# A fused image and graph kernel: which engine rectifies and squares the Gram, where the segment sums live, and how the last stage's buffers are dealt out

### What is the reference?

```
# 1. for each of 32 images (64 channels, 48*48 = 2304 pixels)
xn = xf / nrm                                     # unit pixel vectors
s   = relu(einsum('bcp,bcq->bpq', xn, xn)) ** 2   # the Gram, rectified, squared
g   = einsum('oc,bcp->bop', Wc, xf) + bc
x   = x + einsum('bpq,bcq->bcp', s, g)
# 2. graph attention over edges sorted by target: softmax per target node
e_max = segment_max(e, dst);  ee = exp(e - e_max[dst])
denom = segment_sum(ee, dst)
agg   = segment_sum(h[src] * ee/denom[dst], dst)
# 3. top 2 of 4 experts by the layer norm of agg
for ei in range(4):
    out = out + g_ei * (gelu(x @ W1[ei] + b1[ei]) @ W2[ei] + b2[ei])
```

### What does the change do?

Three things are changed together. In the image stage VectorE now rectifies the Gram from PSUM in two of three steps, and ScalarE squares in all of them; ScalarE still rectifies in every third step. In the segment stage the decay factors `G0`, the sums `S` and the second half of the exponentials `FX` lie in PSUM, ScalarE writes `G0` itself by an exponential with a broadcast input, in place of an exponential and a broadcast copy on VectorE, and its exponential is split in two. In the combine stage the two PSUM buffers of `up` become one and the one of `gb` becomes two, `hg` has three buffers, and `down` runs two steps behind.

```diff
         X = ph("X", [P, 2, NH, CW])
-        FX = ph("FX", [P, 2, NH, CW])
-        G0 = ph("G0", [P, NH, NX + 1, CW + 1])
-        S = ph("S", [P, NH, NX + 1, CW + 1])
+        with ExitStack() as summing:
+            sums_ps = summing.enter_context(nc.psum_tensor("sumsP", [P, 2, 2048], F32))
+        scan_of = lambda k: sums_ps[:, k, 0:NC5 * (CW + 1)].rearrange("p (h e j) -> p h e j", h=NH, e=NX + 1)
+        G0, S = scan_of(0), scan_of(1)
+        FX = sums_ps[:, 1, 1664:1664 + NH * CW].rearrange("p (h j) -> p h j", h=NH)
...
-        hg = ph("hg", [HID, 2, 2, EW])
+        hg = ph("hg", [HID, 3, 2, EW])
-        up = [late.enter_context(nc.psum_tensor(f"up{i}", [P, 2, 512], F32)) for i in range(2)]
-        gb = late.enter_context(nc.psum_tensor("gb", [P, 2, 512], F32))
+        up = late.enter_context(nc.psum_tensor("up", [P, 2, 512], F32))
+        gb = [late.enter_context(nc.psum_tensor(f"gb{i}", [P, 2, 512], F32)) for i in range(2)]
... # TensorE, image stage
-                    at_least(pe, a_rel, STEPS * b + t - 1)
+                    if t % 3 == 2:
+                        pe.wait_ge(a_rel, by_act(STEPS) * b + by_act(t - 1))
+                    else:
+                        at_least(pe, v_rel, by_dve(STEPS) * b + (by_dve(t - 1) if t >= 2 else t - 1))
... # TensorE, combine
-                    if before or i >= 2:
-                        pe.wait_ge(a_hid, b * ESTEPS + i - 1)
+                    if before or i >= 1:
+                        pe.wait_ge(a_hid, b * ESTEPS + i)
-                        last = pe.matmul(up[i % 2][:, h, 0:EW], w1[rows_, k, :], ...)
+                        last = pe.matmul(up[:, h, 0:EW], w1[rows_, k, :], ...)
-                    if before or i >= 1:
-                        pe.wait_ge(v_hg, b * ESTEPS + i)
+                    if before or i >= 2:
+                        pe.wait_ge(v_hg, b * ESTEPS + i - 1)
-                        last = pe.matmul(gb[:, h, 0:EW], pick[:, k, :], ...)
+                        last = pe.matmul(gb[i % 2][:, h, 0:EW], pick[:, k, :], ...)
-                    if i:
-                        down(b, par, i - 1, not before)
+                    if i >= 2:
+                        down(b, par, i - 2, not before)
... # ScalarE, image stage
-                    act.wait_ge(pe_gram, STEPS * b + t + 1)
-                    act.activation(rel..., gram[(par + t) % 2][:, :, 0:w], ACT.Relu, scale=1.0 / SPLIT ** 2).then_inc(a_rel, 1)
-                    if t % 3 == 0:
-                        act.wait_ge(a_rel, STEPS * b + t + 1)
-                        act.activation(s2..., rel..., ACT.Square).then_inc(a_s2, 1)
+                    if t % 3 == 0:
+                        act.wait_ge(pe_gram, STEPS * b + t + 1)
+                        act.activation(rel..., gram[(par + t) % 2][:, :, 0:w], ACT.Relu, scale=1.0 / SPLIT ** 2).then_inc(a_rel, 1)
+                        act.wait_ge(a_rel, by_act(STEPS) * b + by_act(t + 1))
+                    else:
+                        act.wait_ge(v_rel, by_dve(STEPS) * b + by_dve(t + 1))
+                    act.activation(s2..., rel..., ACT.Square).then_inc(a_s2, 1)
... # ScalarE, segment stage
-                act.activation(FX (a h j), X (a h j), ACT.Exp).then_inc(a_exp, 1)
+                act.activation(FX, X[:, 1, :, :], ACT.Exp).then_inc(a_exp, 1)
+                act.activation(G0[:, :, :, 1:CW + 1], X[:, 0, :, :].unsqueeze(2).to_broadcast([P, NH, NX + 1, CW]), ACT.Exp).then_inc(a_decay, 1)
... # VectorE, image stage
-                        dve.wait_ge(a_rel, STEPS * b + t + 1)
-                        dve.tensor_tensor(s2..., rel..., rel..., ALU.mult).then_inc(v_s2, 1)
+                        dve.wait_ge(pe_gram, STEPS * b + t + 1)
+                        dve.tensor_scalar(rel..., gram[(par + t) % 2][:, :, 0:w],
+                                          0.0, 1.0 / SPLIT ** 2, ALU.max, ALU.mult).then_inc(v_rel, 1)
... # VectorE, segment stage
-                        dve.tensor_copy(G0[:, :, :, 1:CW + 1], FX[:, 0, :, :].unsqueeze(2).to_broadcast([P, NH, NX + 1, CW]))
-                        dve.tensor_copy(G1[:, :, NX, 1:CW + 1], FX[:, 1, :, :])
+                        dve.tensor_copy(G1[:, :, NX, 1:CW + 1], FX)
-                                                     FX[:, 1, h, :].unsqueeze(1).to_broadcast([P, NX, CW]), ALU.mult)
+                                                     FX[:, h, :].unsqueeze(1).to_broadcast([P, NX, CW]), ALU.mult)
-                        link(dve.tensor_tensor_scan(S (h e j), G0 (h e j), G1 (h e j), 0.0, ALU.mult, ALU.add))
+                        dve.wait_ge(a_decay, k + 1)
+                        link(dve.tensor_tensor_scan(sums_ps[:, 1, ...], sums_ps[:, 0, ...], G1 (h e j), 0.0, ALU.mult, ALU.add))
... # VectorE, combine
-                    if before or i >= 2:
-                        dve.wait_ge(pe_dn, b * ESTEPS + i - 1)
-                    dve.tensor_tensor(hg[:, i % 2, :, :], gb[:, :, 0:EW], hid[:, i % 2, :, :], ALU.mult).then_inc(v_hg, 1)
+                    if before or i >= 3:
+                        dve.wait_ge(pe_dn, b * ESTEPS + i - 2)
+                    dve.tensor_tensor(hg[:, i % 3, :, :], gb[i % 2][:, :, 0:EW], hid[:, i % 2, :, :], ALU.mult).then_inc(v_hg, 1)
```

More of the change, by code:

```diff
@@ L770, in flow @@
         a_rel = sem("a_rel")
+        v_rel = sem("v_rel")
         a_s2 = sem("a_s2")
-        v_s2 = sem("v_s2")
         pe_acc = sem("pe_acc")
@@ L809, in flow @@
         a_exp = sem("a_exp")
+        a_decay = sem("a_decay")
         v_rows = sem("v_rows")
@@ L1201, in values @@
                 w = CH[c][1]
-                pe.wait_ge(v_s2, by_dve(STEPS) * b + by_dve(u + 1))
-                pe.wait_ge(a_s2, by_act(STEPS) * b + by_act(u + 1))
+                pe.wait_ge(a_s2, STEPS * b + u + 1)
                 if k == 0:
@@ L1259, in _ @@
             pe.wait_ge(ew_in, 160)
-            pe.transpose(up[0][0:HID, 0, 0:NX], b1r[:, :], n.ident[0:NX, 0:NX]).then_inc(pe_b, 1)
+            pe.transpose(up[0:HID, 0, 0:NX], b1r[:, :], n.ident[0:NX, 0:NX]).then_inc(pe_b, 1)
             pe.wait_ge(v_set, 1)
@@ L1288, in down @@
                 for h in (0, 1):
-                    last = pe.matmul(bank[h * C:(h + 1) * C, 0:EW], w2[:, k, :], hg[:, (i + 0) % 2, h, :], start=False, stop=k == NX - 1)
+                    last = pe.matmul(bank[h * C:(h + 1) * C, 0:EW], w2[:, k, :], hg[:, i % 3, h, :], start=False, stop=k == NX - 1)
                 last.then_inc(pe_dn, 1)
@@ L1296, in combine @@
                         pe.wait_ge(tx_in[par], 32 * (nth + 1))
-                    if before or i >= 2:
-                        pe.wait_ge(a_hid, b * ESTEPS + i - 1)
+                    if before or i >= 1:
+                        pe.wait_ge(a_hid, b * ESTEPS + i)
                     for h in (0, 1):
                         rows_ = slice(h * C, (h + 1) * C)
-                        last = pe.matmul(up[i % 2][:, h, 0:EW], w1[rows_, k, :], tne[rows_, par, cp * EW:(cp + 1) * EW], start=True, stop=True)
+                        last = pe.matmul(up[:, h, 0:EW], w1[rows_, k, :], tne[rows_, par, cp * EW:(cp + 1) * EW], start=True, stop=True)
                     last.then_inc(pe_up, 1)
@@ L1304, in combine @@
                         pe.wait_ge(gl_in[par], 96 * (nth + 1))
-                    if before or i >= 1:
-                        pe.wait_ge(v_hg, b * ESTEPS + i)
+                    if before or i >= 2:
+                        pe.wait_ge(v_hg, b * ESTEPS + i - 1)
                     for h in (0, 1):
                         o = h * HALF + cp * EW
-                        last = pe.matmul(gb[:, h, 0:EW], pick[:, k, :], g[0:2 * NX, par, o:o + EW], start=True, stop=True)
+                        last = pe.matmul(gb[i % 2][:, h, 0:EW], pick[:, k, :], g[0:2 * NX, par, o:o + EW], start=True, stop=True)
                     last.then_inc(pe_gb, 1)
-                    if i:
-                        down(b, par, i - 1, not before)
+                    if i >= 2:
+                        down(b, par, i - 2, not before)
                     elif before:
-                        down(b - 1, 1 - par, ESTEPS - 1, False)
+                        down(b - 1, 1 - par, ESTEPS - 2 + i, False)
             mix(pe, combine)
-            down(B - 1, 1, ESTEPS - 1, False)
+            for i in (ESTEPS - 2, ESTEPS - 1):
+                down(B - 1, 1, i, False)
         @block.scalar
@@ L1390, in body @@
                     w = CH[t // PAIRS][1]
-                    act.wait_ge(pe_gram, STEPS * b + t + 1)
-                    if t % 3:
-                        at_least(act, v_s2, by_dve(STEPS) * b + by_dve(t - RELS + 1))
-                    else:
-                        at_least(act, a_s2, by_act(STEPS) * b + by_act(t - RELS + 1))
-                    act.activation(rel[:, t % RELS, 0:2 * w].rearrange("p (j x) -> p j x", j=2), gram[(par + t) % 2][:, :, 0:w], ACT.Relu,
-                                   scale=1.0 / SPLIT ** 2).then_inc(a_rel, 1)
-                    if t % 3 == 0:
```

(47 more changed lines are left out.)

### What did one profiled run look like?

The page is one execution under the profiler, slowest core; times in us unless marked ns, Lnnn a source line. Parts: engine busy times, 40 slices in busy tenths (PEclk is TensorE's granted clock), DMA queues, the critical chain, the costliest instruction groups (busy, mean ns, idle before and its releaser), DMA issues. The chain is left out here.

```text
span 9652.6 us, 67440 instructions
## 1 busy us (share of the span) xinstructions
PE 4375.9 (45%) x19408; PEld 1406.6 (15%) x19408; DVE 4179.0 (43%) x4795; ACT 2871.8 (30%) x3766; POOL 3390.0 (35%) x3444
## 2 busy tenths in 40 slices
PE   0011039991111111111169318999992003777777
PEld 0011013330000000000023102333330001111112
DVE  8999965550000000000035104555557973444445
ACT  0000057760000000000047206777772101333333
POOL 2000000007667666666620660000005875333331
PEclk9855569995555555555589659999996555666677
DMA  0000001011111111111110110110112331111111
GB/s 38 0 0 0 14 19 31 27 31 18 20 22 18 20 17 20 22 17 23 19 23 27 25 20 27 28 31 26 29 30 94 126 105 30 44 44 41 39 44 47
DMA packets 287256, 303.47 MB, mean 31 GB/s; under 512 B 178301, under 2 KB 242024, under 8 KB 286184
## 3 DMA queue, kind: packets, MB, share of 16 engines
q1 hardware_dynamic: 145848, 226.51, 7.7%
q0 software_dynamic: 107840, 72.05, 5.0%
q10 hardware_dynamic: 33280, 1.18, 0.2%
HBM read 139.76 MB, written 140.87 MB: 29 GB/s over the span
## 5 line engine op out<-in xcount | busy, mean ns | idle before, releaser
L1080 POOL DMA_INDIRECT rows<-htab_d,cidx x2624 | 2709.6, 1033 | 1069.6 <-issue 888.9
L1584 DVE TENSOR_TENSOR s<-rel 128x1024 f32<-128x1024 f32 (+1 forms) x960 | 1070.9, 1117 | 4183.3 <-issue 2257.8
L1396 ACT ACTIVATE rel<-gram 128x1024 f32<-128x1024 f32 (+1 forms) x1440 | 1344.9, 940 | 3687.3 <-remote 2561.7
L1228 PE MATMUL gram<-hl 128*128 128x512 f16 (+1 forms) x2880 | 1087.1, 382 | 1898.3 <-issue 1555.0
L1209 PE MATMUL acc<-s,gT 128*64 128x512 f32 (+1 forms) x5760 | 1572.0, 610 | 116.3 <-issue 116.1
L1229 PE MATMUL gram<-hl,lh 128*128 128x512 f16 (+1 forms) x2880 | 1076.9, 379 | 0.2 <-issue 0.2
L1093 POOL DMA_INDIRECT adh<-htab_d,heads x8 | 7.7, 961 | 2761.7 <-DMA htab_d<-hx 2759.0
L1823 DVE TENSOR_TENSOR hg<-gb,hid 128x768 f32<-128x768 f32 x384 | 367.4, 957 | 844.2 <-ACT hid L1464 560.6
L1228 PEld LDWEIGHTS gram<-hl 128*128 128x128 f16 x2880 | 288.9, 100 | 2959.1 <-issue 2337.7
L1464 ACT ACTIVATE hid<-up,b1t 128x768 f32<-128x768 f32 x384 | 343.5, 901 | 1055.9 <-PE up L1301 563.9
L1133 POOL DMA_INDIRECT R<-seg_d,nidx x576 | 548.6, 952 | 191.9 <-issue 168.2
(11 more groups left out here) (330 smaller groups left out, 3911.8 us busy)
## 6 DMA issues: line engine op xcount, KB each, us to landing
rows<-htab_d,cidx POOLq DMA_INDIRECT x2624
raw_d<-rows POOLq DMA_DIRECT2D x32, 984.0 KB
got<-raw_d SPq DMA_DIRECT2D x32, 984.0 KB
seg_d<-got SPq DMA_DIRECT2D x32, 984.0 KB, 3.9
lh<-hl SPq DMA_DIRECT2D x64, 288.0 KB
x_d<-x SPq DMA_DIRECT2D x32, 576.0 KB
tn_d<-tf SPq DMA_DIRECT2D x32, 576.0 KB
tne<-tn_d SPq DMA_DIRECT2D x32, 576.0 KB
```

What stands on the lines that cost most here:

```text
L1080: pool.indirect_dma_start(out=rows[:, c % 2, j, :], out_offset=None, in_=n.htab, in_offset=bass.IndirectOffsetOnAxis(ap=cidx[:, c % 2, j:j ...
L1228: pe.matmul(bank[:, j, 0:w], hl[:, par, pixels], hl[:, par, o:o + w], start=True, stop=False)
L1396: act.activation(rel[:, t % RELS, 0:2 * w].rearrange("p (j x) -> p j x", j=2), gram[(par + t) % 2][:, :, 0:w], ACT.Relu, scale=1.0 / SPLIT ...
L1584: dve.tensor_tensor(s2[:, t % SLOTS, 0:2 * w], rel[:, t % RELS, 0:2 * w], rel[:, t % RELS, 0:2 * w], ALU.mult).then_inc(v_s2, 1)
```

### How long did it take before?

| | |
|---|---|
| median of 3 runs | 9645.43 us (9619.39 to 9659.56) |
| the profiled execution | 9654.48 us, span 9652.6 us |
| PE busy | 4375.9 us, 45% |
| VectorE (DVE) busy | 4179.0 us, 43% |
| ScalarE (ACT) busy | 2871.8 us, 30% |
| GpSimd (POOL) busy | 3390.0 us, 35% |
| mean granted TensorE clock | 0.702 |

### Faster or slower?

Slower: a run takes 1.4% more time than it did.

The kernel after takes 9770.98 us (median of 6 runs, 9764.55 to 9784.16) against 9639.59 us before (6 runs): a ratio of 1.0139, 95% interval 1.0124 to 1.0153, or 131 us slower. The profiled execution took 9743.47 us, 27.5 us less than the median, with a span of 9741.7 us, 89 us longer than the profiled execution before; by stage it shows where most of the difference lies. The bounds are read from the trace: the image stage from the first image's store to the last, the segment stage from there to the start of the last of the 32 running sums, combine from its first Gelu to the end.

The account below looks back on a forecast made before the run. Limits taken: TensorE in undisturbed images, GpSimd's gathers in their stretch, VectorE's chain in the segment stage, TensorE with 411 us idle in combine. Gains 0 + 45 + 100 = 145 us, from 9645 to 9500 us; range 9310 to 9640 us.

Parts of the forecast that it names:

- Segment stage, forecast -45 us: Segment stage, VectorE's chain: broadcast copy (31.5 us) moves to ScalarE and the exponential wait (25.3 us) shrinks; about 45 us less.
- The first half: Segment stage: ScalarE's broadcast copy is hidden by 3.5 us of products, and only half the exponential must be ready; about 45 us.
- The second half: Segment stage: GpSimd's last 328 gathers, 623 us with idle time, end near the chain's end and may take back part.
- the gather stretch: Image stage: engines beside GpSimd's 1891 us are nearly idle; the stretch's length was expected to stay.
- Image stage, forecast 0 with a risk: Image stage: TensorE busy 1363 of 1430 us, so trading rectifying and squaring gains 0; VectorE may delay a Gram bank's release.
- The way to a slower result that the prediction gave: VectorE holds Gram banks, 5 us in some 28 images; single up buffer eats combine's gain: 9740 us; slower had chance 0.13.
- Combine, forecast -100 us: Combine: second gate bank and later down remove part of gb's 257.5 us wait for hg; 100 us, with somewhat better clock.

### Why was the prediction wrong?

The forecast was 9500 us, 145 us faster; measured was 9771 us, 131 us slower. The main cause is the segment stage, worth +95 us: with that stage alone put back the kernel took 9675.7 us. Moving the decay factors and the sums to PSUM took away the brake that VectorE had put on GpSimd's gathers; they then came every 1.34 us on the mean instead of every 1.91 us, and at that rate VectorE's dependent operations were released late, so that a chunk of 18 us took 28 to 40 us while they ran. With the gathers merely spaced to 1.75 us by idle fills, and everything in PSUM left as it was, the kernel took 9606.0 us, 165 us less.

- **Segment stage, forecast -45 us; +95 us. This is the step that failed.** It said: VectorE loses the broadcast copy and most of a wait, and GpSimd's last 328 gathers, 623 us with their idle time, end close to the chain's end and may take part of the gain back. The first half was right in kind and a little large: without gathers a chunk went from 18.0 to 16.9 us, about 35 us in 32 chunks. The second half took the gathers' time for a property of the gathers. The mean of 1576 ns was a mixture: 115 gathers took 0.94 to 1.1 us, 182 took 1.1 to 1.6, and 31, one in each chunk, took 4.6 to 5.4 us, held over the scan with its two SBUF inputs and the copy from SBUF behind it. After the change 299 of the 328 took under 1.1 us and none over 1.6. A sum that takes these operands out of SBUF has to give the gathers a new rate, and then ask what that rate does to their neighbours. The forecast did neither. With the gathers spaced to 1.75 us the stage took 613 us against 667 before, so the gain forecast for it (45 us) was there, and the gathers' rate turned it into a loss. A hint stood in the rows: in the gather stretch from 2170 to 4950 us every other engine was nearly idle, which was read as a fact of that stretch. That it, too, is an effect of gathers at full rate is likely but not shown, since no run spaced the gathers there.
- **What held the gathers.** A gather beside the scan and copy on SBUF took 5.44 us, those beside the scan with PSUM operands 0.94 us. The Trainium skill, "SBUF — State Buffer", section "SBUF: two separate sides", says that VectorE and GpSimd share one pair of SBUF ports under an exclusive lock, which VectorE takes in a two-port mode or, against a GpSimd operation that reads SBUF, with two SBUF inputs; it adds that a DMA issued from GpSimd cannot write its descriptors while VectorE runs in a two-port mode. The trace agrees in kind, and it shows gathers held by the scan, which has two inputs, as well. The Trainium skill, the same page, "A bandwidth-pool intuition that's wrong", has the blocked one go on about 115 ns after VectorE ends; here the gather ended 0.12 to 0.13 us after the copy.
- **Image stage, forecast 0 with a risk; +61 us.** The step was: ScalarE keeps four operations per three steps and has slack, so nothing is lost; if anything, VectorE's side work would hold the Gram banks. The counts were right, and the order was overlooked. ScalarE also empties the banks of the projections, and that work now stood behind a square that first waits for VectorE. TensorE waited for it in four of an image's 45 steps, 0.7 to 1.1 us longer each. With ScalarE emptying these banks first and nothing else changed, the kernel went from 9771 to 9656 us, and the four steps took what they had taken before to 0.01 us. The way to a slower result that the prediction gave (9740 us, with VectorE holding the Gram banks for 5 us per image) thus had the right stage and the wrong mechanism, and it left the largest loss out; that it came near the measured time is luck.
- **Combine, forecast -100 us; -26 us.** The step was: a second gate bank and a later `down` remove part of the 257.5 us in which `gb`, the product that spreads the gate, waits for `hg`, the gate times the Gelu. They do remove it. But the second bank came from `up`, and TensorE now waits there for the Gelu: with this part of the change alone, 273.6 us of that wait against 272.6 us of the old one over equally long stretches. ScalarE's waits with no local releaser stayed (387 against 409 us), and so did the clock (0.68 against 0.69), which the forecast had somewhat better. The kernel with the combine part alone took 9614.3 us against 9640.4, with an interval that just reaches no difference. In the traces its gain was larger (64 us); but the new combine took 1531 to 1576 us in the five profiled kernels that hold it, while the two other stages agreed within 4 us wherever kernels have the same code for them, so 26 us is the safer figure.

What lies inside the late releases stays open. The runs show that they come and go with the spacing of the gathers, and that PSUM operands by themselves do not bring them. They do not show what they wait for: in the kernel after they began only after some 50 gathers (70 us) and outlasted the last one by some 20 us, which looks like a backlog that fills and drains, but no run tests that.

### What carries over to other kernels?

When an operation leaves SBUF for PSUM, look at which transfers of GpSimd it had been holding back: they can speed up, as here, and their new rate can cost other engines more than the operation gains. Before counting an engine's slack as free, list what else stands in its queue behind the new wait, and put work that others wait for ahead of it. When a buffer is given to one product by taking it from another, price the wait that is created with the same care as the one that is removed.

### What did the runs show of the hardware?

- Gathers of 128 rows from GpSimd, back to back at one per about 1.25 us, made VectorE's dependent operations in the segment stage start mostly 0.5 to 1.4 us after the one before them instead of under 0.1, with single waits up to 7.2 us; at 1.75 us per gather none of this was left. It took some 50 gathers to begin. The gathers' queue held the DMA engines for only 12% of their time there (7380 to 7820 us). In the image stage the same is seen but not tested: three images took 704 to 1234 us between stores before (754 to 1158 us after) while gathers ran, against 91 to 98 us without.
- A scan over 1660 elements takes 3.62 us whether the decay factors and the output lie in SBUF or in PSUM. A plain copy of 328 elements got slower from PSUM, 499 ns against 331. The Trainium skill, "VectorE: DVE Perf Modes", section "Why PSUM operands drop a tier", says that a copy loses its two-port mode when its source is in PSUM; the trace agrees for this copy. The copy of the 1640 sums, with other strides, had little to lose (1800 ns from SBUF, 1866 from PSUM).
- ScalarE wrote the 1640 decay factors, an exponential with a broadcast input, in 1523 ns, and this was hidden behind VectorE's products of 3.5 us.
